# Self attentions: three banks for the scores, one working bank for all turns and projections

### Which function is being tuned?

```python
rx = _apply_rope(x)
def proj(W, bias):
    y = rx @ W.T + bias
    return y.reshape(b, s, h, hd).transpose(0, 2, 1, 3)
q, k, v = (proj(Wq, bq), proj(Wk, bk), proj(Wv, bv))
scores = jnp.einsum('bhqd,bhkd->bhqk', q, k) / np.sqrt(hd)
attn = jax.nn.softmax(scores, axis=-1)
attended = jnp.einsum('bhqk,bhkd->bhqd', attn, v)
attended = attended.transpose(0, 2, 1, 3).reshape(b, s, d)
return attended @ Wo.T + bo
...
x = _layernorm(x + _L0_attn_ref(x, L0_attn_Wq, L0_attn_bq, L0_attn_Wk, L0_attn_bk, L0_attn_Wv, L0_attn_bv, L0_attn_Wo, L0_attn_bo), axis=-1)
...
x = _layernorm(x + _L3_attn_ref(x, L3_attn_W_down, L3_attn_tokeys, L3_attn_toqueries, L3_attn_tovalues, L3_attn_W_unify, L3_attn_b_unify), axis=-1)
```

### What was edited?

The scores get a third bank (`S_RING` 2 to 3), and the other rings move up by one bank. The two working banks become one, `WORK`, which all turns and projections share, in the order in which TensorE issues them. The turns at which the small pieces are issued are moved; with the new values each turn J has at most one user of the working bank. The copy of the weighed values keeps its turn (4, as `ZT_AT` - 1 was before) and gets a name of its own, `Z_AT`; the turn of these values comes at 6 in place of 5. All other lines of the diff only replace `A_BANK` and `B_BANK` by `WORK`.

```diff
--- before.py
+++ after.py
@@ -210,9 +210,9 @@
     QUADS = BATCH * PER_BATCH
     LEAD = 7
     HH = H // 2
-    S_RING, T_BANK, T_RING, Z_BANK, A_BANK, B_BANK = 2, 2, 3, 5, 6, 7
-    SRC_AT, Q_AT, K_AT, V_AT, STACK_AT = -26, -22, -20, -2, -16
-    TURN_AT, ZT_AT, ZNT_AT, Y_AT, XT_AT = -3, 5, 18, 19, 22
+    S_RING, T_BANK, T_RING, Z_BANK, WORK = 3, 3, 3, 6, 7
+    SRC_AT, Q_AT, K_AT, V_AT, STACK_AT = -25, -21, -20, -1, -16
+    TURN_AT, Z_AT, ZT_AT, ZNT_AT, Y_AT, XT_AT = -3, 4, 6, 19, 20, 24
     FIRST, LAST = SRC_AT, (BATCH - 1) * PER_BATCH + XT_AT + 2
     TURNED, HALF_UNITS = 6 * 16, G * PER_BATCH // 2
     rotated = name == "L0a"
@@ -253,7 +253,7 @@
         zn = sb("zn", [P, NT, H, DH])
         out_t = sb("out_t", [P, SEQ])
         x_bias = k.src[:, :].rearrange("p (t d) -> p t d", t=NT)
-        mt_ps = ps[:, A_BANK, :].bitcast(BF16)
+        mt_ps = ps[:, WORK, :].bitcast(BF16)

         with phase(k, "chain", "pool_chain", "q_proj", "k_proj", "v_proj", "q_sb", "k_sb", "v_sb", "first_parts",
                    "q_parts", "k_parts", "q_stacked", "first_k", "k_stacked", "turned_0", "turned_1", "turned_2", "q_cleared", "k_cleared",
@@ -262,7 +262,7 @@
-                reader = {A_BANK: None, B_BANK: None}
+                reader = {WORK: None}
...
                 def turn_z(n):
                     pe.wait_ge(s["z_out"], n + 1)
-                    take(B_BANK, "zn_ready", n + 1)
-                    for t in range(NT):
-                        last = pe.transpose(ps[:, B_BANK, t * P:(t + 1) * P], z[:, n % NG, t * P:(t + 1) * P], k.ident)
+                    take(WORK, "zn_ready", n + 1)
+                    for t in range(NT):
+                        last = pe.transpose(ps[:, WORK, t * P:(t + 1) * P], z[:, n % NG, t * P:(t + 1) * P], k.ident)
                     last.then_inc(s["zt_ready"], 1)

...
-                    take(A_BANK, "src_sin" if rotated else "src_ready", b + 1)
+                    take(WORK, "src_sin" if rotated else "src_ready", b + 1)
...
-                    zq = ps[:, B_BANK, :].rearrange("p (t a e) -> p t a e", t=NT, a=G)
+                    zq = ps[:, WORK, :].rearrange("p (t a e) -> p t a e", t=NT, a=G)
...
@@ -487,8 +487,8 @@
                                 copy_zn(batch_at(J, ZNT_AT + 1))
                             if batch_at(J, XT_AT + 1) is not None:
                                 copy_x(batch_at(J, XT_AT + 1))
-                    if group_at(J, ZT_AT - 1) is not None:
-                        copy_z(group_at(J, ZT_AT - 1))
+                    if group_at(J, Z_AT) is not None:
+                        copy_z(group_at(J, Z_AT))

             @block.gpsimd
             def _(pool):
```

More of the change, by code:

```diff
@@ L275, in project_src @@
                         pe.wait_ge(k.xT_in[b], 16)
-                    take(A_BANK, "src_sin" if rotated else "src_ready", b + 1)
-                    pe.matmul(ps[:, A_BANK, :], w(k, name, "rot" if rotated else "down"), k.xTs[:, b, :], start=True,
+                    take(WORK, "src_sin" if rotated else "src_ready", b + 1)
+                    pe.matmul(ps[:, WORK, :], w(k, name, "rot" if rotated else "down"), k.xTs[:, b, :], start=True,
                               stop=True).then_inc(s["src_proj"], 1)
@@ L281, in project_q @@
                     pe.wait_ge(s["src_ready"], b + 1)
-                    take(A_BANK, "q_sb", b + 1)
-                    pe.matmul(ps[:, A_BANK, :], w(k, name, "wq"), src[:, b % 2, :], start=True, stop=True
+                    take(WORK, "q_sb", b + 1)
+                    pe.matmul(ps[:, WORK, :], w(k, name, "wq"), src[:, b % 2, :], start=True, stop=True
                               ).then_inc(s["q_proj"], 1)
                 def project_k(b):
-                    take(A_BANK, "k_sb", b + 1)
-                    pe.matmul(ps[:, A_BANK, :], w(k, name, "wk"), src[:, b % 2, :], start=True, stop=True
+                    take(WORK, "k_sb", b + 1)
+                    pe.matmul(ps[:, WORK, :], w(k, name, "wk"), src[:, b % 2, :], start=True, stop=True
                               ).then_inc(s["k_proj"], 1)
                 def project_v(b):
-                    take(A_BANK, "v_sb", b + 1)
+                    take(WORK, "v_sb", b + 1)
                     for t in range(NK):
-                        last = pe.matmul(ps[:, A_BANK, t * D:(t + 1) * D], src[:, b % 2, t * P:(t + 1) * P],
+                        last = pe.matmul(ps[:, WORK, t * D:(t + 1) * D], src[:, b % 2, t * P:(t + 1) * P],
                                          w(k, name, "wv"), start=True, stop=True)
@@ L310, in turn_maxima @@
                     pe.wait_ge(s["split"], n + 1)
-                    take(A_BANK, "mt_sb", n + 1)
+                    take(WORK, "mt_sb", n + 1)
                     for t in range(NT):
@@ L351, in turn_zn @@
                     pe.wait_ge(s["zn_ready"], NG * (b + 1))
-                    take(B_BANK, "znT_sb", b + 1)
+                    take(WORK, "znT_sb", b + 1)
                     for t in range(NT):
-                        last = pe.transpose(ps[:, B_BANK, t * P:(t + 1) * P], zn[:, t, :, :].rearrange("p h d -> p (h d)"),
+                        last = pe.transpose(ps[:, WORK, t * P:(t + 1) * P], zn[:, t, :, :].rearrange("p h d -> p (h d)"),
                                             k.ident)
@@ L359, in project_out @@
                     pe.wait_ge(s["znT_sb"], b + 1)
-                    take(B_BANK, "y_read", b + 1)
+                    take(WORK, "y_read", b + 1)
                     for t in range(NT):
-                        at = ps[:, B_BANK, t * D:(t + 1) * D]
+                        at = ps[:, WORK, t * D:(t + 1) * D]
                         last = pe.matmul(at, out_t[:, t * P:(t + 1) * P], w(k, name, "wo"), start=True, stop=True)
@@ L367, in turn_x @@
                     pe.wait_ge(s["x_ready"], b + 1)
-                    take(B_BANK, "xT_sb", b + 1)
+                    take(WORK, "xT_sb", b + 1)
                     for t in range(NT):
-                        last = pe.transpose(ps[:, B_BANK, t * P:(t + 1) * P], k.xs[:, b, t, :], k.ident)
+                        last = pe.transpose(ps[:, WORK, t * P:(t + 1) * P], k.xs[:, b, t, :], k.ident)
                     last.then_inc(s["xT_ready"], 1)
@@ L422, in copy_src @@
                         act.wait_ge(s["v_proj"], b - 1)
-                    act.copy(src[:, b % 2, :], ps[:, A_BANK, :]).then_inc(s["src_ready"], 1)
+                    act.copy(src[:, b % 2, :], ps[:, WORK, :]).then_inc(s["src_ready"], 1)
                 def copy_q(b):
@@ L430, in copy_q @@
                         act.wait_ge(s["q_parts"], b - 1)
-                    act.activation(qf[:, :], ps[:, A_BANK, :], ACT.Identity, bias=w(k, name, "bq") if biased else 0.0
+                    act.activation(qf[:, :], ps[:, WORK, :], ACT.Identity, bias=w(k, name, "bq") if biased else 0.0
                                    ).then_inc(s["q_sb"], 1)
@@ L439, in copy_k @@
                         act.wait_ge(s["k_parts"], b - 1)
-                    act.activation(kf[:, :], ps[:, A_BANK, :], ACT.Identity, bias=w(k, name, "bk") if biased else 0.0
+                    act.activation(kf[:, :], ps[:, WORK, :], ACT.Identity, bias=w(k, name, "bk") if biased else 0.0
                                    ).then_inc(s["k_sb"], 1)
@@ L454, in copy_zn @@
                         act.wait_ge(s["y_ready"], b)
-                    act.copy(out_t[:, :], ps[:, B_BANK, :]).then_inc(s["znT_sb"], 1)
+                    act.copy(out_t[:, :], ps[:, WORK, :]).then_inc(s["znT_sb"], 1)
                 def copy_x(b):
                     act.wait_ge(s["xT_ready"], b + 1)
-                    act.copy(k.xTs[:, b, :], ps[:, B_BANK, :]).then_inc(s["xT_sb"], 1)
+                    act.copy(k.xTs[:, b, :], ps[:, WORK, :]).then_inc(s["xT_sb"], 1)
                 def first_k_rows():
@@ L602, in values @@
                         out = v[:, b % 2, t, :, 0:DH]
-                        pv = ps[:, A_BANK, t * D:(t + 1) * D].rearrange("p (h d) -> p h d", h=H)
+                        pv = ps[:, WORK, t * D:(t + 1) * D].rearrange("p (h d) -> p h d", h=H)
                         if biased:
@@ L614, in sine @@
                         dve.wait_ge(s["src_ready"], b)
-                    dve.tensor_tensor(turned[:, 1, :], ps[:, A_BANK, :], w(k, name, "sin"), ALU.mult).then_inc(s["src_sin"], 1)
+                    dve.tensor_tensor(turned[:, 1, :], ps[:, WORK, :], w(k, name, "sin"), ALU.mult).then_inc(s["src_sin"], 1)
                 def normalize(n):
@@ L647, in add_out @@
                     dve.wait_ge(s["biased"], b + 1)
-                    dve.tensor_tensor(k.resid[:, :, :], ps[:, B_BANK, :].rearrange("p (t d) -> p t d", t=NT), x_bias[:, :, :],
+                    dve.tensor_tensor(k.resid[:, :, :], ps[:, WORK, :].rearrange("p (t d) -> p t d", t=NT), x_bias[:, :, :],
                                       ALU.add).then_inc(s["y_read"], 1)
```

### What did one profiled run look like?

One profiled execution on the slowest core, in us unless ns is written; L12 is line 12 of the kernel. 1 busy time (PEld: TensorE's weight loads), 2 busy tenths in 40 slices (PEclk: granted clock), 3 DMA queues, 4 the chain that ended last, 5 costly groups with the idle time before them and its releaser, 6 DMA issues. The chain is left out here.

```text
span 3179.0 us, 43632 instructions
## 1 busy us (share of the span) xinstructions
PE 2673.7 (84%) x15373; PEld 1238.2 (39%) x15420; DVE 2051.8 (65%) x5405; ACT 1338.2 (42%) x2298; POOL 973.9 (31%) x1214
## 2 busy tenths in 40 slices
PE   6996869987875988898988999977864999698998
PEld 1332424433322442354563444443432232344555
DVE  6884761159997655666784666656576887573444
ACT  2664643266552551221213433425641567363221
POOL 3202100058895101333433555543044110200000
PEclk9998879988887999999999999988875999798999
DMA  5310410000001500122230000003100220330000
GB/s 119 68 32 16 96 29 1 0 1 0 1 0 34 121 14 6 41 51 55 51 71 19 1 1 1 1 3 62 19 1 15 49 45 17 73 74 1 4 4 7
DMA packets 52134, 95.66 MB, mean 30 GB/s; under 512 B 14966, under 2 KB 36266, under 8 KB 46462
## 3 DMA queue, kind: packets, MB, share of 16 engines
q1 hardware_dynamic: 49468, 89.68, 13.5%
q10 hardware_dynamic: 2448, 3.18, 0.5%
HBM read 46.20 MB, written 1.38 MB: 15 GB/s over the span
## 5 line engine op out<-in xcount | busy, mean ns | idle before, releaser
L1860 POOL TENSOR_TENSOR mamba_dbu<-mamba_du,mamba_b 128x512 f32<-128x512 f32 x128 | 245.6, 1919 | 41.3 <-DVE stream L1890 12.5
L1890 DVE TENSOR_TENSOR_SCAN stream<-mamba_da,mamba_dbu 128x512 f32<-128x512 f32 x128 | 217.1, 1697 | 15.9 <-issue 10.7
L1620 PE MATMUL ps<-stream,weights 128*128 128x512 f32 x256 | 155.9, 718 | 61.8 <-DVE stream L1900 45.1
L2724 DVE CUSTOM_DVE_ANT_0 ps<-ps,bconst 128x512 f32<-128x512 f32 (+3 forms) x256 | 119.3, 511 | 115.9 <-PE ps L2566 115.9
L577 DVE TENSOR_REDUCE L3a_negmax<-ps 128x1 f32<-128x512 f32 x256 | 162.4, 683 | 40.3 <-PE ps L306 29.0
L577 DVE TENSOR_REDUCE L0a_negmax<-ps 128x1 f32<-128x512 f32 x256 | 162.4, 683 | 38.7 <-PE ps L306 35.7
L408 ACT ACTIVATE L0a_probs<-ps 128x512 f32<-128x512 f32 x256 | 143.6, 599 | 71.4 <-PE ps L325 69.8
L408 ACT ACTIVATE L3a_probs<-ps 128x512 f32<-128x512 f32 x256 | 143.7, 600 | 69.2 <-PE ps L325 67.6
L165 POOL TENSOR_SCALAR vareps<-mv 128x4 f32<-128x4 f32 x24 | 8.8, 369 | 509.3 <-DVE mv L1356 509.0
L2787 ACT ACTIVATE skv_probs<-ps 128x1024 f32<-128x1024 f32 (+3 forms) x128 | 90.1, 704 | 176.7 <-PE ps L2591 176.7
L190 PE MATMUL ps<-stream,xT 128*64 128x512 f32 x512 | 130.0, 625 | 15.0 <-DVE moa_v L2347 7.2
(11 more groups left out here) (621 smaller groups left out, 6486.2 us busy)
## 6 DMA issues: line engine op xcount, KB each, us to landing
moa_masks<-picked SPq DMA_DIRECT2D x32, 512.0 KB
stream<-stream SPq DMA_DIRECT2D x28, 192.0 KB
stream<-gate_up_down_in SPq DMA_DIRECT2D x16, 272.0 KB, 3.7
stream<-value_output_in SPq DMA_DIRECT2D x16, 256.0 KB, 3.5
moa_gateb<-gates SPq DMA_DIRECT2D x32, 128.0 KB
stream<-ffn_in SPq DMA_DIRECT2D x16, 180.5 KB, 3.3
L0a_qs<-L0a_qs SPq DMA_DIRECT2D x16, 128.0 KB
L0x_qs<-L0x_qs SPq DMA_DIRECT2D x16, 128.0 KB
```

The source lines that it names most:

```text
L1620: pe.matmul(ps[:, SUM_BANK + j, :], k.ident, hc[:, (J * i + j) % RING, :], start=n == 0, stop=n == N - 1).then_inc(s["summed"], 1)
L1860: pool.tensor_tensor(dbu[:, m % RING, :], du[:, b % 2, j, :], bsb[:, i % B_RING, :], ALU.mult).then_inc(s["dbu_ready"], 1)
L1890: dve.tensor_tensor_scan(out=hs[:, m % RING, :], data0=da[:, m % RING, :], data1=dbu[:, m % RING, :], initial=0.0, op0=ALU.mult, op1=ALU.a ...
L2724: last = dve.tensor_tensor_reduce(ps[:, bank + a, 0:n], ps[:, bank + a, 0:n], later[:, SEQ - n:], -1.0, 3e38, ALU.add, ALU.min, negmax[:, ...
```

### How fast was the old version?

| what | value |
|---|---|
| median of 3 runs | 3181.26 us |
| the profiled execution | 3180.67 us, its span 3179.0 us |
| TensorE busy | 2673.7 us (84%) |
| VectorE busy | 2051.8 us (65%) |
| ScalarE busy | 1338.2 us (42%) |
| granted TensorE clock, mean | 0.915 |
| plain scores of the layer 0 block, first to last | 32.9 to 261.1 us |
| plain scores of the layer 3 block, first to last | 2463.1 to 2690.9 us |

### What did the forecast say?

The prediction took TensorE, the engine nearer to full, to bound what the two self attentions can win. It took 11 us off per block, 22 us for both, with 3159 us likeliest and a range of 3137 to 3178 us.

### What happened to the run time?

Run time went down by 1.0%.

The kernel after takes 3149.9 us (median of 4 runs, 3148.7 to 3152.4) beside 3181.7 us for the kernel before on the same chip: 31.8 us less, a ratio of 0.9898 with a 95% interval of 0.9886 to 0.9909. It is faster, by 1.0%.

What follows compares the result with a forecast made beforehand.

Steps and rivals of the forecast that it cites:

- VectorE and TensorE hold each other up through two score banks: In both self attentions neither engine is saturated alone: maxima stand 38.7 and 40.3 us, mostly for scores, scores wait for maxima.
- the 0.84 us of a weight load behind a weighing: In the self attention timeline, a weight load was said to have waited 0.84 us for a maximum.
- 11 us per block for the third bank: In the two self attention blocks, the predicted gain: 11 us per block, 22 us for both.
- the shared working bank costs little: In the self attentions, a turn has at most one user and its reader has about a turn to finish.
- the late read of the result: Working bank read late in its turn, four times a block, for about 1 us, included in the 11 us.
- The way in which the kernel could have become slower: A third of some 120 working bank uses hold TensorE 0.68 us, third bank wins nothing: 27 us later; slower chance 0.08.
- the weighing is longer than what two banks hold in reserve: In the self attentions, weighing keeps TensorE 1.06 us, VectorE's reserve is one maximum of about 0.68 us; VectorE idles 0.72 us.
- a third bank covers it: In the self attentions, a third score bank adds one maximum of reserve, which covers the weighing of 1.06 us.
- what can be won is bounded by TensorE's idle time: In the self attentions, TensorE idles 3.5 to 3.9 us in 50, about 15 us over some 206 us, plus hidden waits.

### Why was the prediction right, and where it was not?

The prediction was 3159 us, faster, with a range of 3137 to 3178 us. Measured were 3149.9 us, inside the range: 31.8 us less than the kernel before in place of 22.

**The main cause.** In the two self attentions the third score bank is the larger cause, worth about 21.7 of the 31.8 us: with the change made in all but that bank the kernel took 3172.0 us. It lets TensorE issue plain scores that two banks held back: its waits for maxima ahead of them were 23.2 us in the two blocks without the bank and 12.1 us with it. The other 10 us are the turns at which the small pieces are issued: with these moves alone, two score banks and two working banks, it took 3171.8 us.

**That VectorE and TensorE hold each other up through two score banks** was right. VectorE's idle time ahead of the maxima fell from 79.0 to 47.9 us in the two blocks, 31.1 us, and TensorE, busy 46.1 to 46.6 us in stretches of 50 us before, was busy 48.1 to 49.0 us after. One reading behind it was wrong: the 0.84 us of a weight load behind a weighing are no wait for a maximum. They stand there in 106 of 112 cases before and in all 112 after, with the third bank, and in 24 of these no maximum is named: they are the length of the weighing. TensorE's waits for maxima show at its plain scores: 25.5 us in the two blocks before, 12.1 us after.

**The size, 11 us per block for the third bank,** was right for that bank (21.7 us for two blocks). It was chosen below a bound, not added up, so that it fits this closely is in part luck. The prediction also put the whole change's gain there, and the blocks gave 18 us each. The term that it left out is the moved turns, 10 us for both blocks; it counted them only as what makes one working bank harmless.

**That the shared working bank costs little** was right, and the late read of the result, put at about 1 us four times a block, does not show in the time: with the moved turns one working bank takes 3172.0 us, two take 3171.8 us. It does show where the weighing is cut to a quarter of its columns: there TensorE waits three times for it from 100 to 250 us, 2.4 us in all. The way in which the kernel could have become slower, uses of the bank that hold TensorE, exists: with the turned outputs moved alone, into the turns of the projections, the kernel took 3200.7 us, 19 us more, and TensorE stood up to 1.36 us for the reader of a working bank used twice in a turn. With one piece per turn that wait is not there.

**That the weighing is longer than what two banks hold in reserve, and that a third bank covers it,** was right as to the place and half right as to the cover. Of the 79.0 us that VectorE idled ahead of the maxima before, 53.0 us lay behind weighings; with the moves and two banks it was 43.0 us, with the third bank 29.2 us. So the bank took a third off and did not cover the weighing. With the weighing cut to a quarter of its columns and nothing else changed the idle time fell to 36.6 us, 7.6 us of it behind weighings, but 18.0 us past the start of the blocks were still there: two banks also run short at other pieces, and a part may be due to a clock that fell there for a while. Whether the bank would be worth as much without the burst stays open. With the short weighing the whole change took the kernel from 3142.6 to 3108.0 us, but the moves, worth 10 us with the whole weighing, are in these 34.6 us, and so is the clock that fell in the first of the two kernels. In a stretch at full clock VectorE did 5.9% more work by the change with the short weighing and 9.0% more with the whole one. How the rest of the loss divides over splits of the maxima, norms and projections was not measured. One case stands in the trace of the kernel after: VectorE's 2.36 us on the norm's output stop TensorE for 1.23 us even with three banks.

**That what can be won is bounded by TensorE's idle time, about 15 us per block and hidden waits on top,** held for the bank, about 11 us per block. The whole change brought 18 us per block, more than the visible idle time, and after it TensorE is still idle 1.0 to 1.9 us in 50.

### What carries over to other kernels?

Where two engines share a ring of banks and each shows idle time for the other while neither is full, one more bank is worth trying, and the idle time of the fuller engine is a first estimate of its worth. Here that engine was TensorE, with 3.4 to 3.9 us idle in 50, and the bank was worth 21.7 us in two blocks of some 206 us with both kinds of scores; the engine then stood at up to 98%. A bank for it can be had by merging working banks, if the small pieces are spread so that each has a turn of its own. That spreading is worth trying by itself, and only as a whole: here one part of the moves gave nothing and the other cost 19 us, while both together gained 10. To price one part of a change, compare two kernels that differ in that part alone: the two with the short weighing differed in the moves too, and so could not price the bank.

### What did the runs show of the hardware that was not expected?

With the weighing cut to a quarter and two score banks the granted clock fell inside the block: 1.00 from 100 to 120 us, with TensorE busy 8.06 us in the last ten of these, then 0.66 as the mean from 120 to 130 us, and 1.00 again. Within these ten it was 0.50, the lower of the two levels of 1.2 and 2.4 GHz, from 120.4 to 127.0 us; the same happened from 175.0 to 181.6 and from 229.6 to 236.2 us. With three banks and the moved turns it stayed at 1.00 from 60 to 220 us, though TensorE was busy only 7.75 us from 120 to 130 us. Ahead of that it was the other way round: from 33 to 55 us the mean was 1.00 with two banks and 0.84 with three. Why it fell in the one kernel and not in the other was not tested. By VectorE's busy time, 16.7 us in these three stretches (19.8 us) and 92.8% of the time at full clock beside them, an estimated 2 us per block went with it. Two kernels that differ so are to be compared in stretches of the same clock.
